# Zero points of the quantised layer: subtracted from the weights on the chip instead of corrected by extra products

## The chip, the cores and the metric

The program runs on the 8 cores of one Trainium2 chip. Each core takes 128 of the 1024 rows of x (two batches of 64) through all layers by itself; no core waits for another. The time is that of the slowest core, in microseconds (us) on the device. A core has TensorE (PE), VectorE (DVE), ScalarE (ACT), GpSimd (POOL) and SyncE (SP, which here only issues DMAs); each has its own instruction stream, and they wait for each other by semaphores. GpSimd also issues DMAs, among them all that convert a type on the way.

## The reference, cut to what matters

Eight layers, each added to x behind a layer norm: cross attention, a clustered linear layer, latent attention, a ranked linear layer, rotary attention, a gated feed-forward layer ("gated"), linear attention, and last a feed-forward layer with quantised weights ("quantised"). The last one is

```python
def dequantize(imatrix, scales, zeros, group_size, out_dtype):   # group_size 128
    rs = jnp.repeat(scales, group_size, axis=0)
    rz = jnp.repeat(zeros, group_size, axis=0)
    return ((imatrix.astype(rs.dtype) - rz.astype(rs.dtype)) * rs).astype(out_dtype)
gate_proj = dequantize(gate_w, gate_s, gate_z, ...)   # 512 x 1792; zeros, scales 4 x 1792
up_proj = dequantize(up_w, up_s, up_z, ...)           # 512 x 1792
down_proj = dequantize(down_w, down_s, down_z, ...)   # 1792 x 512; zeros, scales 14 x 512
x = x + jnp.dot(silu(jnp.dot(x, gate_proj)) * jnp.dot(x, up_proj), down_proj)
```

All integer weights and zero points lie in 0 to 15, so a weight, a zero point and their difference are exact in bf16.

## The kernel before

`Memory` holds what lives through all layers: x_own (the core's rows), xn (normalised), xT (turned), eight PSUM banks `m.ps` ("bank" in the profile), and `f3_w`, the quantised weights in bf16: per hidden tile t of 128 (14 of them) 512 columns each of gate, up and down. A layer is a `Phase` with one function per engine. The order on every engine is the order in which these functions write it: a list `schedule` of (step, index) says in which order a phase calls its steps, each engine takes the steps that concern it, and `beside` hooks put instructions of another layer in between. There is no scheduler.

The plain f32 weights come through `Stream` (L165), a ring of eight 512 KB pieces loaded by SP in the order of use. `f3_w` is loaded in seven pairs of tiles from int32 to bf16 by GpSimd (`load_weights`, L1514), one pair behind each of the first seven groups of the latent attention.

Quantised layer: x is split into three bf16 parts whose sum is x (L1556, L1558, L1612). For every hidden tile TensorE makes gate and up with the raw integers, 24 matmuls of 128 columns, one PSUM region per group of 128 inputs (L1690). VectorE scales the four gate groups by their column of scales and adds them up (L1624). ScalarE scales the four up groups (L1578), GpSimd adds them (L1532, L1534, L1536). ScalarE makes the silu (L1581), VectorE the hidden tile (L1637), which is split into three bf16 parts in turn (L1588, L1542, L1593, L1547), and TensorE multiplies these by the raw down weights (L1704). VectorE scales and adds the down products four tiles later, between its gate operations (L1647). The zero points come in by rank: per tile a product of -scale x zero with the group sums of x (L1676) is copied to `f3_gate_up` by ScalarE (L1569), and gate and up are added to that; for the down weights TensorE collects the group sums of the hidden tiles (L1696) and multiplies them once at the end by -scale x zero (L1710). -scale x zero is made by VectorE from small loads (`scale_zeros`, L1603), twice in the gated layer and once in the linear attention; GpSimd clears two of these tiles in the rotary attention (L1498), and SP loads them (L1510). The result is turned back by TensorE (L1713) and added to x (L1658).

Gated layer: TensorE makes gate and up in three chunks (512, 512 and 352 columns, L52), ScalarE the silu (L1278), VectorE the hidden chunk (L1296), TensorE turns it (L1327) and multiplies by the down weights (L1337). The normalisation behind each layer is a chain on VectorE: statistics (L103 to L105), 1/sqrt by three Newton steps of L95 and L99, and the scaling L113. `keep_running` (L219) repeats filler matmuls while TensorE waits for it. Linear attention, between gated and quantised layer, is L1412 to L1428 and another such normalisation.

## Time and profile before

| what | value |
|---|---|
| median of 3 runs | 400.26 us (400.14 to 400.44) |
| the profiled execution, its own time | 402.1 us |
| span of its slowest core (3), first to last instruction | 400.3 us (cores: 394.3 to 400.3) |
| busy, share of the span: PE / DVE / ACT / POOL | 88% / 50% / 29% / 17% |
| chain of waits: PE / DVE / ACT / issue / POOL | 76% / 12% / 5% / 4% / 2% |
| quantised layer: first L1690 to the end of the last add L1658 | 346.10 to 397.83 us |
| the same layer, 358 to 386 us: PE / DVE / ACT / POOL busy | 28.00 / 22.54 / 20.38 / 22.04 of 28.00 us |
| linear attention on the chain: L1439, and L1446 second half | 0.77 and 0.60 us |
| GpSimd's DMA queue (the seven pair loads) | 5.51 MB, 9.1% of 16 engines' span |
| share of the DMA engines busy, 308 to 320 / 320 to 346 us | 0.74 to 0.80 / 0.00 |

"Span" and all times of rows are within the profiled execution; comparing two kernels is done by the runs. An engine's busy share says how full it is on the average; the chain of waits says which engine's work was, at each moment, what the end waited for.

### The profile page before, as it was taken

The numbers are of one execution on the slowest core, as the hardware profiler recorded it, in microseconds if no ns is written. First come the engines' busy times: TensorE is split into PE (matmuls) and PEld (weight loads), VectorE is DVE, ScalarE is ACT, GpSimd is POOL, SyncE is SP. The second block draws the span as 40 slices with busy tenths as digits, with TensorE's granted clock in tenths as the row PEclk, the third lists the DMA queues.
The fourth block names the chain that finished last, engine by engine and source line by source line (L and its number), as shares of the span: only waits on it lengthen the run. The fifth ranks groups of instructions, "written<-read, shape, count | busy, mean of one in ns | idle before, by whom it ended". The sixth has DMA issues, their size and how long they took to land.

```text
span 400.3 us, 5142 instructions; the slowest of 8 cores (394.3 to 400.3 us)
## 1 busy us (share of the span) xinstructions
PE 353.2 (88%) x1739; PEld 220.9 (55%) x1739; DVE 200.9 (50%) x631; ACT 117.8 (29%) x345; POOL 69.5 (17%) x114
## 2 busy tenths in 40 slices
PE   0898779869999999988877999999889998789976
PEld 0698636556666656645434455555444544568854
DVE  6658534442553455344365455555240237378784
ACT  2545112142233223320102111112212110577761
POOL 2400000011011101100013111111000000177781
PEclk9999898998999999999898899999999998999997
DMA  7980127657999999995371996666546700000000
GB/s 191 269 285 1 49 72 247 201 139 155 241 196 274 273 246 235 273 247 185 112 215 33 241 273 210 208 208 210 170 145 162 264 0 0 2 3 2 2 2 26
DMA packets 20249, 62.75 MB, mean 157 GB/s; under 512 B 2858, under 2 KB 3754, under 8 KB 20216
## 3 DMA queue, kind: packets, MB, share of 16 engines
q1 hardware_dynamic: 18312, 56.84, 47.4%
q0 software_dynamic: 1904, 5.51, 9.1%
q8 instruction: 16, 0.26, 0.3%
q14 instruction: 17, 0.14, 0.1%
HBM read 67.58 MB, written 0.26 MB: 169 GB/s over the span
## 4 chain that ended last, share of the span: by engine, by line
PE 76%; DVE 12%; ACT 5%; issue 4%; POOL 2%; DMA 1%; DVEq 0%; ACTq 0%; POOLq 0%
PE bank L52 18%; PE bank L1109 13%; PE bank L1045 7%; PE bank L1100 4%; PE bank L1690 4%; PE bank L1072 4%; PE bank L796 3%; PE bank L1704 3%; PE bank L1053 2%; PE bank L1337 2%; PE bank L635 2%; PE bank L1676 2%; PE bank L1203 1%; PE bank L219 1%; PE bank L1083 1%
## 5 line engine op out<-in xcount | busy, mean ns | idle before, releaser
L52 PE MATMUL bank<-sb_weights,sb_x_normed_turned 128*128 128x512 f32 (+1 forms) x176 | 82.0, 603 | 2.1 <-ACT sb_x_normed_turned L233 2.1
L1109 PE MATMUL bank<-sb_weights,sb_heads 128*128 128x512 f32 x128 | 58.7, 594 | 0.8 <-DVE sb_heads L1010 0.8
L52 PEld LDWEIGHTS bank<-sb_weights,sb_x_normed_turned 128*128 128x128 f32 x176 | 32.3, 197 | 29.8 <-issue 25.5
L838 POOL TENSOR_TENSOR sb_probs<-sb_probs,sb_a_rtotal 128x256 f32<-128x256 f32 (+1 forms) x16 | 10.8, 672 | 202.3 <-DVE sb_a_rtotal L1001 202.3
L1109 PEld LDWEIGHTS bank<-sb_weights,sb_heads 128*128 128x128 f32 x128 | 23.1, 190 | 24.1 <-issue 23.0
L1045 PE MATMUL bank<-sb_weights,sb_a_kvT 128*128 128x256 f32 x128 | 28.9, 379 | 0.0
L883 ACT ACTIVATE sb_qT<-bank 128x512 f32<-128x512 f32 x16 | 9.6, 597 | 63.5 <-PE bank L1053 63.5
L1045 PEld LDWEIGHTS bank<-sb_weights,sb_a_kvT 128*128 128x128 f32 x128 | 24.2, 190 | 6.2 <-issue 3.3
L1624 DVE SCALAR_TENSOR_TENSOR sb_f_gate_up<-bank,sb_f_scales,sb_f_gate_up 128x128 f32<-128x128 f32 x56 | 19.4, 346 | 10.8 <-ACT sb_f_gate_up L1569 9.1
L1072 PEld LDWEIGHTS bank<-sb_kT,sb_qT 128*128 128x128 f32 x128 | 17.1, 198 | 10.8 <-issue 6.5
L1690 PE MATMUL bank<-sb_f_x_part,sb_f_w 128*128 128x128 bf16 x336 | 21.1, 219 | 0.0
L1072 PE MATMUL bank<-sb_kT,sb_qT 128*128 128x128 f32 (+1 forms) x128 | 17.2, 279 | 3.4 <-ACT sb_qT L883 1.7
L1690 PEld LDWEIGHTS bank<-sb_f_x_part,sb_f_w 128*128 128x128 bf16 x336 | 19.2, 98 | 1.3 <-DVE sb_f_gate_up L1624 0.7
L796 PE MATMUL bank<-sb_weights,sb_ctx_turned_own 128*128 128x256 f32 x64 | 17.3, 433 | 1.6 <-issue 1.6
L906 ACT ACTIVATE sb_probs<-bank,sb_a_nbias 128x128 f32<-128x128 f32 x32 | 11.3, 366 | 23.6 <-DVE sb_a_nbias L999 23.6
L1010 DVE COPY sb_heads<-bank 128x512 f32<-128x512 f32 x16 | 11.0, 686 | 14.2 <-PE bank L1100 14.2
L974 DVE TENSOR_REDUCE sb_a_mean_square<-sb_a_squares 128x6 f32<-128x768 f32 x8 | 7.6, 952 | 20.8 <-ACT sb_a_squares L875 20.8
L1647 DVE SCALAR_TENSOR_TENSOR sb_probs<-bank,sb_f_down_scales,sb_probs 128x128 f32<-128x128 f32 x52 | 16.8, 342 | 2.4 <-PE bank L1704 2.4
L998 DVE TENSOR_REDUCE sb_a_max<-bank 128x4 f32<-128x512 f32 x8 | 5.5, 692 | 23.4 <-PE bank L1072 23.4
L993 DVE TENSOR_TENSOR sb_probs<-sb_probs,sb_a_mask 128x256 f32<-128x256 f32 x8 | 3.4, 425 | 27.4 <-ACT sb_probs L900 27.4
L796 PEld LDWEIGHTS bank<-sb_weights,sb_ctx_turned_own 128*128 128x128 f32 x64 | 14.1, 223 | 5.1 <-issue 2.8
L1532 POOL TENSOR_TENSOR sb_qT<-sb_qT 128x256 f32<-128x256 f32 x7 | 5.1, 729 | 65.1 <-ACT sb_qT L1578 65.1
(270 smaller groups left out, 579.6 us busy)
## 6 DMA issues: line engine op xcount, KB each, us to landing
sb_weights<-in_a_w SPq DMA_DIRECT2D x80, 512.0 KB, 5.2
sb_f_w<-in_f_w POOLq DMA_DIRECT2D x7, 768.0 KB, 10.2
sb_weights<-in_f_down SPq DMA_DIRECT2D x5, 512.0 KB, 5.7
sb_weights<-in_f_gate SPq DMA_DIRECT2D x4, 512.0 KB, 4.3
sb_weights<-in_f_up SPq DMA_DIRECT2D x4, 512.0 KB, 4.1
sb_weights<-in_c_w SPq DMA_DIRECT2D x2, 512.0 KB, 9.5
sb_weights<-in_r_w SPq DMA_DIRECT2D x2, 512.0 KB, 8.9
sb_l_x_twice<-in_x SPq DMA_DIRECT2D x3, 256.0 KB, 5.5
```

The lines of the kernel that those rows point to most:

```text
L52: last = pe.matmul(ps, m.xT[:, k, :], w[:, i * width:(i + 1) * width], start=(k == 0), stop=(k == KT - 1))
L796: last = pe.matmul(m.ps[bank][:, c], m.ctxT_own[:, k, :], w[:, k * KV:(k + 1) * KV], start=(k == 0), stop=(k == KT - 1))
L906: last = act.activation(prob[:, j, :], s_ps[:, j * KEYS:(j + 1) * KEYS], ACT.Exp, bias=nb[:, j:j + 1], accum_out=tot[:, j:j + 1])
L1010: ve.tensor_copy(o[:, :, :, :].rearrange("p h b r -> p b h r"), src).then_inc(s_oc, 1)
L1045: last = pe.matmul(kv_ps[:, b * KV:(b + 1) * KV], rows, w[:, k * KV:(k + 1) * KV], start=(k == 0), stop=(k == KT - 1))
L1072: last = pe.matmul(s_ps[:, at * KEYS:(at + 1) * KEYS], qT[:, b, 2 * hp:2 * hp + 2, :].rearrange("p h r -> p (h r)"), kT[:, 0, b * C:(b + 1 ...
L1100: last = pe.matmul(o_ps[:, b * 256:(b + 1) * 256], lhs, rhs, start=True, stop=True)
L1109: last = pe.matmul(y_ps[:, :], o[:, h, :, :].rearrange("p b r -> p (b r)"), w[:, c], start=(g == 0 and h == 0), stop=(g == G - 1 and h == ...
L1624: gate = ve.scalar_tensor_tensor(a, g_ps[u][:, g * P:(g + 1) * P], sgu[:, 0, t, g:g + 1], a, ALU.mult, ALU.add)
L1647: ins = ve.scalar_tensor_tensor(a, ps, scale, a, ALU.mult, ALU.add)
L1690: last = pe.matmul(ps[u][:, g * P:(g + 1) * P], w[:, t, c:c + P], xp[i][:, g, :], start=(i == 0), stop=(i == PARTS - 1))
L1704: last = pe.matmul(d_ps[t % 2][:, k * P:(k + 1) * P], w[:, t, c:c + P], hp[i][:, u, :], start=(i == 0), stop=(i == PARTS - 1))
```

## The change

The correction products are gone: L1676, L1696, L1710 and L1569, L1536, `scale_zeros`, the memsets and the small loads that fed them, and xT in the quantised layer (the copy L1555). Instead, for each of the seven pairs of tiles, a row of 3072 zero points is loaded from int32 to bf16 into all 128 partitions (`load_zeros`, three buffers) and subtracted from the pair of `f3_w` in place (`subtract`), three pairs by VectorE, four by GpSimd. TensorE waits for a pair's subtraction before its first tile. The first gate group is now a plain scaling (no addend), the sum of up is read from `scaled`, and the closing product is a transpose.

```diff
@@ gated_feedforward
+    def gpsimd(pool):
+        pool.wait_ge(s_g, 1)
+        beside.gpsimd(pool)
+    ph.gpsimd = gpsimd
...
-        def down(c):
+
+        def gate(c):
             beside.beside(ve, c)
-        run(schedule, dict(up=up, down=down))
+        run(schedule, dict(gate=gate, up=up))
@@ quantised_feedforward
+    PAIRS, RING = QT // 2, 3
+    zeros = [m.sb(f"f3_zeros_{i}", [P, 2, W3], BF16) for i in range(RING)]
+    BY_VECTOR = (0, 2, 4)
...
+    def load_zeros(pool, i):
+        if i >= RING:
+            pool.wait_ge(*zeros_off(i - RING))
+        dst = zeros[i % RING][:, :, :].rearrange("p t n -> p (t n)")
+        pool.dma_start(dst, m.d["f3_zeros"][i:i + 1, :].to_broadcast([P, 2 * W3])).then_inc(s_wz[i], 16)
+
+    def subtract(eng, i):
+        pair = w[:, 2 * i:2 * i + 2, :]
+        eng.wait_ge(s_wz[i], 32)
+        eng.tensor_tensor(pair, pair, zeros[i % RING][:, :, :], ALU.subtract).then_inc(zeros_off(i)[0], 1)
...
-            pool.wait_ge(s_add, 3 * t + 2)
-            pool.tensor_tensor(acc[:, u, 1, :], acc[:, u, 1, :], scaled[u][:, 0, :], ALU.add).then_inc(s_add, 1)
...
-        act.activation(xT[:, :, :], src, ACT.Copy).then_inc(m.s_xT, 1)
         act.activation(xp[0][:, :, :], src, ACT.Copy).then_inc(s_parts, 1)
...
-            act.activation(acc[:, t % 2, :, :], corr_ps[:, 0:2 * P].rearrange("p (j t) -> p j t", j=2), ACT.Copy).then_inc(s_corrc, 1)
...
-                act.wait_ge(s_add, 3 * (t - 1))
+                act.wait_ge(s_hid, t - 1)
...
+                if g == 0:
+                    gate = ve.tensor_scalar(a, part, scale, None, ALU.mult)
...
-            if t % 4 == 0:
-                pe.wait_ge(s_w[t // 4], 16 * min(2, QT // 2 - t // 2))
+            if t % 2 == 0:
+                pe.wait_ge(*zeros_off(t // 2))
...
-            last = pe.matmul(m.ps[1][:, k * P:(k + 1) * P], out_acc[:, k, :], m.ident[:, :], start=False, stop=(k == KT - 1))
+            last = pe.transpose(m.ps[1][:, k * P:(k + 1) * P], out_acc[:, k, :], m.ident[:, :])
@@ build
+        def zeros_early(pool, g):
+            if g in (1, 3, 5):
+                quantised.load_zeros(pool, g // 2)
+        beside.beside = zeros_early
...
+        beside_gated.beside = lambda ve, c: quantised.subtract(ve, 2 * c)
+
+        def zeros_late(pool):
+            quantised.subtract(pool, 1)
+            quantised.load_zeros(pool, 4)
+            quantised.load_zeros(pool, 3)
+            quantised.load_zeros(pool, 5)
+            quantised.subtract(pool, 3)
+            quantised.load_zeros(pool, 6)
+            quantised.subtract(pool, 5)
+            quantised.subtract(pool, 6)
+        beside_gated.gpsimd = zeros_late
```

GpSimd, before, from the last group of the rotary attention into the quantised layer's first two tiles (L838 scales probabilities, L847 adds the rotated queries):

```order
L847 TENSOR_TENSOR sb_q_rows<-sb_a_q_cos,sb_a_q_sin 128x512
L838 TENSOR_TENSOR sb_probs<-sb_probs,sb_a_rtotal 128x128
L1532 TENSOR_TENSOR sb_qT<-sb_qT 128x256
L1534 TENSOR_TENSOR sb_qT<-sb_qT 128x128
L1536 TENSOR_TENSOR sb_f_gate_up<-sb_f_gate_up,sb_qT 128x128
```

The same place now; the DMAs are loads 4, 3 and 5, then 6, the subtractions 1, 3, 5 and 6, all between the start of the gated layer and the quantised one:

```order
L847 TENSOR_TENSOR sb_q_rows<-sb_a_q_cos,sb_a_q_sin 128x512
L838 TENSOR_TENSOR sb_probs<-sb_probs,sb_a_rtotal 128x128
L1526 TENSOR_TENSOR sb_f_w<-sb_f_w,sb_f_zeros 128x3072
L1520 DMA sb_f_zeros<-in_f_zeros 128x3072 x3
L1526 TENSOR_TENSOR sb_f_w<-sb_f_w,sb_f_zeros 128x3072
L1520 DMA sb_f_zeros<-in_f_zeros 128x3072
L1526 TENSOR_TENSOR sb_f_w<-sb_f_w,sb_f_zeros 128x3072 x2
L1541 TENSOR_TENSOR sb_qT<-sb_qT 128x256
L1543 TENSOR_TENSOR sb_qT<-sb_qT 128x128
```

GpSimd had nothing to do in the gated layer and the linear attention; it now has four subtractions and four loads there, and per tile one addition fewer (L1536).

VectorE, the gated layer before, from its row scale to the addition to x (f_hidden is the hidden chunk):

```order
L95 SCALAR_TENSOR_TENSOR sb_rsqrt_tmp<-sb_rsqrt_half,sb_ln_rstd 128x1
L99 SCALAR_TENSOR_TENSOR sb_ln_rstd<-sb_rsqrt_tmp,sb_ln_rstd 128x1
L1296 SCALAR_TENSOR_TENSOR sb_f_hidden<-bank,sb_ln_rstd,sb_f_silu 128x512 x2
L1296 SCALAR_TENSOR_TENSOR sb_f_hidden<-bank,sb_ln_rstd,sb_f_silu 128x352
L1603 SCALAR_TENSOR_TENSOR sb_f_scale_zero<-sb_f_zero,sb_f_scale_zero 4x1792 x2
L1301 TENSOR_TENSOR sb_x_own<-sb_x_own,bank 128x512
```

And now (L1301 is the hidden chunk here, L1307 the addition to x, L1526 the subtractions 0, 2 and 4):

```order
L99 SCALAR_TENSOR_TENSOR sb_ln_rstd<-sb_rsqrt_tmp,sb_ln_rstd 128x1
L1526 TENSOR_TENSOR sb_f_w<-sb_f_w,sb_f_zeros 128x3072
L1301 SCALAR_TENSOR_TENSOR sb_f_hidden<-bank,sb_ln_rstd,sb_f_silu 128x512
L1526 TENSOR_TENSOR sb_f_w<-sb_f_w,sb_f_zeros 128x3072
L1301 SCALAR_TENSOR_TENSOR sb_f_hidden<-bank,sb_ln_rstd,sb_f_silu 128x512
L1526 TENSOR_TENSOR sb_f_w<-sb_f_w,sb_f_zeros 128x3072
L1301 SCALAR_TENSOR_TENSOR sb_f_hidden<-bank,sb_ln_rstd,sb_f_silu 128x352
L1307 TENSOR_TENSOR sb_x_own<-sb_x_own,bank 128x512
```

Each hidden chunk of VectorE now stands behind a subtraction, and the third of these waits for load 4, which GpSimd issues behind its own first subtraction.

## Rows read from the trace of the kernel before

**Rows 1.** Chain of waits, one period of the last layer: start us, us, what.

```profile
365.12 0.63 PE bank L1676 x2
365.75 0.32 PE bank L1696 x2
366.07 0.78 PE bank L1704 x12
366.85 1.34 PE bank L1690 x24
```

**Rows 2.** Timeline, same period: start us, us, engine, instruction, [idle before <-releaser].

```profile
361.70 0.35 DVE L1624 SCALAR_TENSOR_TENSOR sb_f_gate_up<-bank,sb_f_scales,sb_f_gate_up 128x128 f32<-128x128 f32 x1 [0.57 <-ACT sb_f_gate_up L1569]
362.10 1.14 ACT L1578 ACTIVATE sb_probsT<-bank,sb_f_scales 128x128 f32<-128x128 f32 x4 [0.29 <-PE bank L1690]
363.32 0.73 POOL L1532 TENSOR_TENSOR sb_probsT<-sb_probsT 128x256 f32<-128x256 f32 x1 [0.50 <-ACT sb_probsT L1578]
363.78 0.42 DVE L1637 TENSOR_TENSOR sb_f_hidden<-sb_f_silu,sb_f_gate_up 128x128 f32<-128x128 f32 x1
...
364.29 0.39 ACT L1569 ACTIVATE sb_f_gate_up<-bank 128x256 f32<-128x256 f32 x1
...
364.77 0.35 DVE L1624 SCALAR_TENSOR_TENSOR sb_f_gate_up<-bank,sb_f_scales,sb_f_gate_up 128x128 f32<-128x128 f32 x1 [0.57 <-ACT sb_f_gate_up L1569]
...
365.07 0.43 POOL L1547 TENSOR_TENSOR sb_f_hidden_part<-sb_f_hidden_rest,sb_f_hidden_part 128x128 bf16<-128x128 f32 x1
```

**Rows 3.** Timeline, head of the last layer and its first tiles.

```profile
342.50 0.60 ACT L1555 ACTIVATE sb_x_normed_turned<-bank 128x512 f32<-128x512 f32 x1 [8.61 <-PE bank L227]
342.99 0.59 ACT L1556 ACTIVATE sb_f_x_part<-bank 128x512 bf16<-128x512 f32 x1
...
345.00 0.69 DVE L1612 TENSOR_TENSOR sb_f_x_part<-sb_q_rows,sb_f_x_part 128x512 bf16<-128x512 f32 x1 [0.70 <-ACT sb_f_x_part L1558]
...
346.10 1.51 PE L1690 MATMUL bank<-sb_f_x_part,sb_f_w 128*128 128x128 bf16 x24
...
347.65 1.14 ACT L1578 ACTIVATE sb_qT<-bank,sb_f_scales 128x128 f32<-128x128 f32 x4 [1.06 <-PE bank L1690]
...
348.81 1.28 ACT L1581 ACT_TABLE_LOAD   x1
...
352.22 0.46 DVE L1637 TENSOR_TENSOR sb_f_hidden<-sb_f_silu,sb_f_gate_up 128x128 f32<-128x128 f32 x1
...
358.57 0.35 DVE L1624 SCALAR_TENSOR_TENSOR sb_f_gate_up<-bank,sb_f_scales,sb_f_gate_up 128x128 f32<-128x128 f32 x1 [0.57 <-ACT sb_f_gate_up L1569]
```

**Rows 4.** Timeline, the closing product of the last layer.

```profile
395.94 1.16 PE L1713 MATMUL bank<-sb_ident,sb_probs 128*128 128x128 f32 x8 [0.17 <-DVE sb_probs L1647]
```

**Rows 5.** Line L1514 asked for, the weight loads of the last layer.

```profile
DMA to landing us min/median/max: 8.0/10.2/13.0
```

**Rows 6.** Timeline, gated layer: first gate chunk, last turn, normalisation behind it.

```profile
302.46 0.69 ACT L1278 ACTIVATE sb_f_silu<-bank,sb_ln_rstd 128x512 f32<-128x512 f32 x1 [1.53 <-PE bank L52]
...
325.04 0.49 PE L1327 MATMUL bank<-sb_ident,sb_f_hidden 128*128 128x128 f32 x3
...
331.34 0.22 DVE L95 SCALAR_TENSOR_TENSOR sb_rsqrt_tmp<-sb_rsqrt_half,sb_ln_rstd 128x1 f32<-128x1 f32 x1
```

**Rows 7.** Timeline, VectorE with two SBUF inputs beside GpSimd, two places.

```profile
4.79 1.26 POOL L381 TENSOR_TENSOR sb_l_ctx_split<-sb_l_ctx_twice,sb_l_ctx_split 64x512 fp32r<-64x512 f32 x1 [3.82 <-ACT sb_l_ctx_split L406]
4.92 1.15 DVE L95 SCALAR_TENSOR_TENSOR sb_rsqrt_tmp<-sb_rsqrt_half,sb_l_rstd 128x1 f32<-128x1 f32 x1
...
228.25 1.27 POOL L847 TENSOR_TENSOR sb_q_rows<-sb_a_q_cos,sb_a_q_sin 128x512 f32<-128x512 f32 x1 [1.08 <-DVE sb_a_q_sin L957]
228.29 1.31 DVE L967 TENSOR_TENSOR sb_a_k_sin<-sb_a_keys_values,sb_a_sin 128x64 f32<-128x64 f32 x1
```

**Rows 8.** Stretches: us, busy PE PEld DVE ACT POOL, granted clock, DMA, GB/s.

```profile
218.00:224.00 6.00, 5.94 (x16) 3.54 (x16) 1.46 (x4) 0.77 (x2) 0.34 (x1) 0.50 0.71 111
...
350.00:354.00 4.00, 2.94 (x31) 2.10 (x32) 2.48 (x7) 3.25 (x13) 2.60 (x6) 1.00 0.01 2
```

More of the change, by code:

```diff
@@ L1522, in quantised_feedforward @@
         schedule += [("last_parts", t - 2)] if 2 <= t <= QT + 1 else []
-        schedule += [("zero", t + 1)] if t + 1 < QT else []
         schedule += [("hidden", t - 1)] if 1 <= t <= QT else []
@@ L1623, in gate_up @@
             for g in range(KT):
-                gate = ve.scalar_tensor_tensor(a, g_ps[u][:, g * P:(g + 1) * P], sgu[:, 0, t, g:g + 1], a, ALU.mult, ALU.add)
+                part, scale = g_ps[u][:, g * P:(g + 1) * P], sgu[:, 0, t, g:g + 1]
+                if g == 0:
+                    gate = ve.tensor_scalar(a, part, scale, None, ALU.mult)
+                else:
+                    gate = ve.scalar_tensor_tensor(a, part, scale, a, ALU.mult, ALU.add)
                 gate.then_inc(s_acc, 1)
@@ L1661, in tensor @@
     def tensor(pe):
-        pe.wait_ge(m.s_xT, turned(7))
-        pe.wait_ge(s_small, 144)
-        for g in range(KT):
-            last = pe.matmul(misc_ps[0:UP + KT, 0:P], in_group[:, g, :], xT[:, g, :], start=(g == 0), stop=(g == KT - 1))
-        last.then_inc(s_xs, 1)
-        def zero(t):
-            if t == 0:
-                pe.wait_ge(s_xsc, 2)
-                pe.wait_ge(s_sz, 3)
-            else:
-                pe.wait_ge(s_corrc, t)
-            pe.matmul(corr_ps[:, 0:2 * P], sz[:, t * P:(t + 1) * P], xs[:, :, :].rearrange("p j t -> p (j t)"), start=True, stop=True).then_inc(s_corr, 1)
         def gate_up(t):
             u = t % 2
-            if t % 4 == 0:
-                pe.wait_ge(s_w[t // 4], 16 * min(2, QT // 2 - t // 2))
+            if t % 2 == 0:
+                pe.wait_ge(*zeros_off(t // 2))
             if t == 0:
@@ L1840, in lay_out @@
     d["f3_down_scales"] = c(q("down_s").reshape(QT, KT, P).transpose(2, 1, 0).reshape(P, -1))
-    for name in ("gate", "up", "down"):
-        d[f"f3_{name}_scale_rows"], d[f"f3_{name}_zero_rows"] = q(f"{name}_s"), q(f"{name}_z")
-    in_group = np.zeros((P, QT, UP + KT), f32)
-    for g in range(QT):
-        in_group[:, g, [g] + [UP + g] * (g < KT)] = 1.0
-    d["f3_in_group"] = in_group.reshape(P, -1)
+    zero_rows = lambda z: z.reshape(KT, QT, P).transpose(1, 0, 2).reshape(QT, D)
+    d["f3_zeros"] = np.concatenate([zero_rows(q("gate_z")), zero_rows(q("up_z")), q("down_z")], axis=1).reshape(QT // 2, -1)
     d["blocks"] = np.kron(np.eye(P // 8, dtype=f32), np.ones((8, 8), f32))
```

88 lines of the change are left out of this document (26 added, 62 removed).

## The prediction

> **What bounds the kernel now.** I read the page first, then the chain of waits over the last quarter, the timelines of the last layer and of the layers ahead of it, and last the places where VectorE and GpSimd run side by side. The chain of waits lies 76% on TensorE: everything else counts only where TensorE waits. In the last layer, the quantised one, a hidden tile costs TensorE four pieces in a row: 0.63 us zero product of gate and up (L1676), 0.32 us hidden sums (L1696), 0.78 us down product (L1704) and 1.34 us gate and up product (L1690), together 3.07 us; from tile 4 to the last gate product the chain holds nothing else [rows 1]. VectorE's L1624 also comes every 3.07 us, 361.70 and 364.77, and this is a second circle of the same length: eight operations of VectorE 0.26 us apart (2.08), hidden product L1637 0.42, then ScalarE's copy of the zero product L1569, and only then the next L1624 [rows 2]. Both circles lose a member by the change. Ahead of tile 4 the second circle and ScalarE's table load lead, and TensorE is partly idle [rows 3].
>
> **What goes in the last layer.** All times are of the profiled execution (402.1 us, span 400.3 us); the median of the runs shown is 400.26 us, and the difference is applied to that.
> (1) Head. The copy L1555 is gone, so x's first part starts at 342.50 for 342.99 and each step behind it 0.49 us earlier: L1612 ends at 345.20 for 345.69. TensorE no longer passes L1676 before its first L1690, which starts at 345.25 for 346.10 [rows 3]. Gain 0.85.
> (2) Tiles 0 to 3. L1578 of tile 0 starts at 346.80, takes 1.14, the table load 1.28 and the silu 0.31, with gaps 349.57; GpSimd's two sums are done before. So the first hidden product comes at 349.66 for 352.22 and tile 2's gate scaling at 350.15. Two tiles on, at about 2.35 and 2.0 us each (four dependent operations in 1.5, the hidden product in 0.46, waits), tile 4 begins at 354.5 for 358.57 [rows 3]. That is 4.07, less the 0.85 counted: gain 3.2.
> (3) Tiles 4 to 13, nine intervals. TensorE's own work falls to 0.78 + 1.34 = 2.12 us. VectorE's circle is 2.08 + 0.42 = 2.50. A third circle binds slightly later. From the start of L1578 it is 1.22 us to GpSimd's L1532 and 1.75 more to L1547, of which L1536 takes 0.5 that goes; L1547 0.43, 0.06 to TensorE, 0.78 and 1.34 there, 0.04 to L1578 again: 5.12 us over two tiles, 2.56 each [rows 1, 2]. I take 2.56 (range 2.45 to 2.65): 9 x 0.51 = 4.6.
> (4) Tail. Without L1696 and L1536 the last down product starts about 1.0 us earlier. The closing product, eight records in 1.16 us, becomes a transpose with half as many: 0.6 [rows 4]. ScalarE's L1578 will stand some 0.3 us further behind VectorE than now, and the tail inherits that. Gain 1.3.
> Sum: 0.85 + 3.2 + 4.6 + 1.3 = 9.95, say 10.0 us (8.5 to 11).
>
> **What goes elsewhere.** GpSimd's two memsets in the rotary attention held up L847, but TensorE was itself busy to the point where L847 ended: nothing, at most 0.7. SP issues seven small loads fewer, ahead of a weight stream that TensorE did not wait for: nothing. VectorE's scalings of the zeros lay beside TensorE's products or behind the normalisation: nothing.
>
> **What is added.** Seven pairs of tiles each get a load of zeros and a subtraction of 128x3072 bf16. A load writes as many bytes as a weight load, which takes 10.2 us from issue to landing (8.0 to 13.0) [rows 5] and, by the share of GpSimd's queue in the table (9.1% of the span over seven), 0.091 x 400.3 / 7 = 5.2 us of all sixteen engines. Loads 0 to 2 are issued in the rotary attention, where GpSimd waits for VectorE between L838 and L847 and TensorE is fed in advance: hidden. The subtraction is in no row. On VectorE the nearest is L1612, 512 columns in 0.69 us [rows 3]: at most 6 x 0.69 = 4.1 us, perhaps half. Three stand ahead of L1296, each time in six idle microseconds: hidden, if their data are there. On GpSimd 0.43, 0.73 and 1.26 us at 128, 256 and 512 columns (L1547, L1532, L381) [rows 2, 7] make about 2.09 ns a column, 1.26 + 2560 x 2.09 ns = 6.6 us; bounds 3.3 (bf16 at double rate) and 10. I take 6.6, since L1547 writes bf16 and has no gain from it.
>
> **GpSimd's timetable.** It starts when the first gate chunk is done, at 302.45 [rows 6]. Subtraction 1 ends at 309.1. Load 4 is issued until 309.9 and lands at 319.3; behind it VectorE's subtraction 4 and L1296 end by 324.0, and TensorE turns that chunk at 325.04 [rows 6]: in time. Load 3 is behind load 4 in the queue and lands 5.2 us later, 324.5 (320.1 if it took no time of its own, 327.3 if load 4 takes 13.0). Subtraction 3: 324.5 to 331.1. Load 6 is issued until 331.9. Subtraction 5: 331.9 to 338.5. Load 6 lands at 339 to 341, and subtraction 6 is over when the last layer first asks GpSimd for a sum.
>
> **What that stands beside.** From 331.34 VectorE runs the chain of L95 and L99 and then L113, 1.9 us, the normalisation behind the gated layer [rows 6]; TensorE only repeats filler products. L95 and L99 take two inputs from SBUF. Rows 7 show what GpSimd does to such operations: the very L95, 0.22 us long, takes 1.15 at 4.92 while GpSimd's L381 runs from 4.79 to 6.05; L967 takes 1.31 and ends with L847. VectorE does not slow down, it stands until GpSimd's instruction ends. (L1624, which reads one bank and one SBUF tensor, keeps its 0.35 beside GpSimd [rows 2].) Here that instruction lasts 6.6 us. While load 6 is issued VectorE gets the first L95, L99 and L95 done, then it stands from 331.9 to 338.5: cost 6.6. With load 3 at 320.1 subtraction 5 ends at 334.1: cost 2.8. With load 3 at 327.3, 2.6 of subtraction 3 and 6.6 of subtraction 5: cost 9.2, and up to 2.1 by subtraction 6 in the next normalisation. TensorE is idle meanwhile, and after a pause its granted clock can read 0.50 for 6 us [rows 8]; linear attention's 0.77 and 0.60 us on the chain (table) would then double: 0 to 1.4, I take 0.9.
> The Trainium skill says the same of these ports: by "SBUF — State Buffer", section "Who interferes with whom", the pair of ports is an exclusive lock, and a VectorE instruction with two SBUF inputs is blocked by a GpSimd instruction that reads SBUF until it is over. By that rule the 6.6 us are paid in full; if the two merely shared bandwidth, the time would be near 391. Rows 7 agree with the rule.
>
> **The sum.** -10.0 + 6.6 + 0.9 = -2.5, and 400.26 - 2.5 = **397.8 us**. Own range 395.3 to 400.3.
>
> **Rivals.**
> A, the subtractions are out of the way in time: load 3 lands near 320, or bf16 halves GpSimd's time and subtraction 5 is over by 331. Then 0 to 2.8 is paid: 390.3 to 393, named at 391. For it: a landing can take 8.0 [rows 5], and no row shows GpSimd reading bf16. Against: L1547.
> B, slower: load 3 lands behind 327, because loads 4, 3 and 5 meet the gated layer's weights, or a subtraction takes 8 us and more. VectorE stands twice in one normalisation and perhaps again in the next: 9.2 + 2.1 + 1.4 - 10.0 = +2.7, **403.0**. It decides once more than 9.1 us are lost beside the 0.9. For it: landings up to 13.0. Against: the weight stream ends near 320.
> C, the clock: with 2.12 us of work in 2.56 (83%), and less in tiles 0 to 3, TensorE is granted half speed in the last layer as in 218 to 224. For six microseconds a tile then takes 4.24 us for 2.56: 2.4 us and the way back, 401. Against: 1.00 at 350 to 354 with TensorE 74% busy [rows 8].
> D, the change removes work but the tiles still come every 3.07 us, by a circle I did not see: 397.8 + 4.6 = 402.4.
>
> **Chances.** Forecast 0.50, A 0.22, B 0.16, C 0.07, D 0.05. The range 390.5 to 402.8 cuts A's lower end and half of B. What a measurement of this kernel can tell from no change is about 0.2%, so 399.46 to 401.06 is "same". Of the forecast's 0.50, 0.43 is below that and 0.07 in it; A is below; B and D are above; C has 0.04 in it and 0.03 above. Faster 0.65, same 0.11, slower 0.24.
>
> **What would show it.** L1690 starting every 2.5 to 2.6 us in tiles 4 to 13, and the last layer, from its first L1690 to the last add, about 9 us shorter. A subtraction of 6.6 us on GpSimd. One L95, L99 or L113 behind the gated layer with a duration of microseconds that ends with a GpSimd subtraction. No wait of TensorE ahead of the turn at 325. I am wrong if that normalisation keeps its 2 us, if subtraction 3 is over before 326 or begins behind 328, or if the granted clock falls inside tiles 2 to 13.

## The result: 2.4% slower, and where it went

The changed kernel takes 411.95 us (median of 9 runs, 408.56 to 449.76) beside 400.81 us for the kernel before on the same chip. The ratio is 1.0241, 95% interval 1.0207 to 1.0274. (Some runs of either kernel have the cores of one die at a lower granted clock throughout; ratios, here and below, leave those out, medians do not.) The prediction said 397.8 us, with 402.8 at the upper end and 0.24 for slower. It was wrong, in the sign too.

The profiled execution took 409.91 us. The page of its slowest core, 4: span, busy time, the chain of waits, three groups of instructions, and DMA issues (KB each, median us from issue to landing):

```profile
span 408.1 us, 4960 instructions; the slowest of 8 cores (402.0 to 408.1 us)
PE 344.4 (84%) x1669; PEld 215.4 (53%) x1669; DVE 205.3 (50%) x631; ACT 111.8 (27%) x327; POOL 89.3 (22%) x109
...
PE 67%; DVE 12%; DMA 6%; ACT 6%; issue 4%; POOL 3%; DVEq 0%; ACTq 0%; POOLq 0%
...
L1526 POOL TENSOR_TENSOR sb_f_w<-sb_f_w,sb_f_zeros 128x3072 bf16<-128x3072 bf16 x4 | 23.9, 5987 | 36.2 <-DMA sb_f_zeros<-in_f_zeros 18.9
...
L1666 PE MATMUL bank<-sb_f_x_part,sb_f_w 128*128 128x128 bf16 x336 | 22.2, 228 | 2.9 <-DVE sb_f_x_part L1599 2.9
L1343 PE MATMUL bank<-sb_weights,sb_f_hiddenT 128*128 128x512 f32 (+1 forms) x22 | 16.0, 873 | 8.5 <-DMA sb_weights<-in_f_down 7.8
...
sb_f_zeros<-in_f_zeros POOLq DMA_DIRECT2D x7, 768.0 KB, 12.8
sb_weights<-in_f_down SPq DMA_DIRECT2D x5, 512.0 KB, 19.9
```

The chain of waits holds 6% of DMA, the gated layer's down weights, where it held 1%. L1343, which was L1337 and waited for no weights, has been idle 7.8 us for them, and they need 19.9 us from issue to landing where the page of before has 5.7. The timeline of TensorE in the gated layer (start us, us, instruction, idle before it and who ended it):

```profile
316.63 1.88 PE L1343 MATMUL bank<-sb_weights,sb_f_hiddenT 128*128 128x512 f32 x4
323.14 3.78 PE L1343 MATMUL bank<-sb_weights,sb_f_hiddenT 128*128 128x512 f32 x4 [4.63 <-DMA sb_weights<-in_f_down]
329.56 3.75 PE L1343 MATMUL bank<-sb_weights,sb_f_hiddenT 128*128 128x512 f32 x4 [2.64 <-DMA sb_weights<-in_f_down]
333.88 3.78 PE L1343 MATMUL bank<-sb_weights,sb_f_hiddenT 128*128 128x512 f32 x4 [0.57 <-DMA sb_weights<-in_f_down]
```

The stretches that hold these rows (us, busy PE PEld DVE ACT POOL, granted clock, DMA share, GB/s):

```profile
312.00:316.00 4.00, 4.00 (x15) 2.57 (x14) 0.04 (x1) 0.81 (x2) 0.00 (x0) 1.00 0.94 134
316.00:320.00 4.00, 2.51 (x10) 1.05 (x8) 0.00 (x0) 0.60 (x1) 0.00 (x0) 1.00 0.98 167
320.00:324.00 4.00, 0.86 (x1) 0.50 (x2) 2.25 (x2) 0.00 (x0) 0.00 (x0) 0.70 1.05 222
324.00:328.00 4.00, 2.92 (x4) 0.67 (x2) 0.00 (x0) 0.00 (x0) 0.73 (x1) 0.50 0.99 201
328.00:332.00 4.00, 2.44 (x3) 1.17 (x4) 0.00 (x0) 0.00 (x0) 4.00 (x1) 0.50 0.95 252
```

The DMA engines are full from 308 to 332, where before they stood at 0.74 to 0.80 until 320 and at 0.00 behind it. TensorE waits, its granted clock falls within the first wait (0.70 in 320 to 324) and stands at 0.50 until 336, and four product records that took 1.88 us take 3.78. From the first L1278 (300.92) to the add of x (341.82) the gated layer needs 40.90 us; before it was 26.59 (302.46 in [rows 6] to 329.05). On the eight cores it is 37.9 to 41.6 now, and 26.58 or 26.59 before.

Behind it, the normalisation. Timelines of VectorE and GpSimd:

```profile
341.19 5.99 POOL L1526 TENSOR_TENSOR sb_f_w<-sb_f_w,sb_f_zeros 128x3072 bf16<-128x3072 bf16 x1 [1.06 <-DMA sb_f_zeros<-in_f_zeros]
...
344.12 3.08 DVE L95 SCALAR_TENSOR_TENSOR sb_rsqrt_tmp<-sb_rsqrt_half,sb_ln_rstd 128x1 f32<-128x1 f32 x1
347.23 0.16 DVE L99 SCALAR_TENSOR_TENSOR sb_ln_rstd<-sb_rsqrt_tmp,sb_ln_rstd 128x1 f32<-128x1 f32 x1
347.42 0.22 DVE L95 SCALAR_TENSOR_TENSOR sb_rsqrt_tmp<-sb_rsqrt_half,sb_ln_rstd 128x1 f32<-128x1 f32 x1
```

The first L95, 0.22 us long in [rows 6], takes 3.08 and ends when GpSimd's subtraction does. That is the pattern of [rows 7], and it costs 2.86 us. On the other cores this L95 takes 2.4 to 4.7, on core 0 hardly (0.43).

The last layer gained what was forecast, nearly. The chain of waits over two tiles (start us, us, what), which answers to [rows 1]:

```profile
377.96 0.05 issue
378.01 0.84 PE bank L1677 x12
378.85 1.35 PE bank L1666 x24
380.20 0.04 issue
380.24 1.14 ACT sb_probsT L1574 x4
381.38 0.07 issue
381.45 0.74 POOL sb_probsT L1541
382.19 0.07 issue
382.26 0.46 POOL sb_probsT L1543
382.71 0.40 POOL sb_f_hidden_part L1554
383.11 0.05 issue
383.15 0.84 PE bank L1677 x12
```

From 378.01 to 383.15 the chain passes one product step of TensorE, then ScalarE's scaling, GpSimd's two sums and its part of the hidden tile, and is back: 5.14 us for two tiles. This is the third circle of the prediction (5.12), and it binds.

The account of the slowest core of each, after against before: start of the gated layer 1.54 earlier (within the spread of the cores), gated layer +14.31, from the add of x to the end of the next L113 (second normalisation) 15.94 for 12.24, +3.70, from there to TensorE's transposes L227 -0.39, and from there to the end of the last add 47.70 for 55.97, -8.27. Sum +7.81; the spans differ by 7.8.

### The profile page after: what moved, and what is told of

Read it like the earlier page. It is cut to its first block, busy times and chain, and to the rows that moved or that the text cites. A ratio compares the mean times of both kernels' runs of the same rounds, so it can differ in the third digit from the quotient of the medians.

```text
span 408.1 us, 4960 instructions; the slowest of 8 cores (402.0 to 408.1 us)
## 1 busy us (share of the span) xinstructions
PE 340.6 (83%) x1669; PEld 215.1 (53%) x1669; DVE 206.2 (51%) x631; ACT 111.7 (27%) x327; POOL 89.1 (22%) x109
## 3 DMA queue, kind: packets, MB, share of 16 engines
q1 hardware_dynamic: 18080, 56.41, 45.6%
q0 software_dynamic: 2912, 11.01, 17.3%
HBM read 78.16 MB, written 0.26 MB: 192 GB/s over the span
## 4 chain that ended last, share of the span: by engine, by line
PE 66%; DVE 14%; DMA 6%; ACT 6%; POOL 4%; issue 4%; DVEq 0%; ACTq 0%
PE bank L52 17%; PE bank L1109 13%; PE bank L1045 7%; DMA sb_weights<-in_f_down 6%; PE bank L1100 4%; PE bank L1072 4%; PE bank L796 3%; PE bank L1053 3%; PE bank L1666 2%; PE bank L635 2%; DVE sb_rsqrt_tmp L95 2%; PE bank L1677 2%; PE bank L1343 2%; ACT sb_probsT L1574 1%; PE bank L1083 1%
## 5 line engine op out<-in xcount | busy, mean ns | idle before, releaser
L52 PE MATMUL bank<-sb_weights,sb_x_normed_turned 128*128 128x512 f32 (+1 forms) x176 | 83.0, 609 | 2.1 <-ACT sb_x_normed_turned L233 2.1
L838 POOL TENSOR_TENSOR sb_probs<-sb_probs,sb_a_rtotal 128x256 f32<-128x256 f32 (+1 forms) x16 | 10.7, 672 | 199.9 <-DVE sb_a_rtotal L1001 199.9
L1526 POOL TENSOR_TENSOR sb_f_w<-sb_f_w,sb_f_zeros 128x3072 bf16<-128x3072 bf16 x4 | 24.0, 5989 | 35.3 <-DMA sb_f_zeros<-in_f_zeros 19.6
L1666 PE MATMUL bank<-sb_f_x_part,sb_f_w 128*128 128x128 bf16 x336 | 23.4, 234 | 3.1 <-DVE sb_f_x_part L1599 2.9
L1666 PEld LDWEIGHTS bank<-sb_f_x_part,sb_f_w 128*128 128x128 bf16 x336 | 22.0, 106 | 3.5 <-issue 3.1
L1343 PE MATMUL bank<-sb_weights,sb_f_hiddenT 128*128 128x512 f32 (+1 forms) x22 | 14.2, 782 | 10.3 <-DMA sb_weights<-in_f_down 9.6
L1677 PE MATMUL bank<-sb_f_hidden_part,sb_f_w 128*128 128x128 bf16 x168 | 13.4, 238 | 8.6 <-POOL sb_f_hidden_part L1554 8.2
L796 PE MATMUL bank<-sb_weights,sb_ctx_turned_own 128*128 128x256 f32 x64 | 17.9, 442 | 1.9 <-issue 1.9
L1010 DVE COPY sb_heads<-bank 128x512 f32<-128x512 f32 x16 | 11.0, 687 | 14.2 <-PE bank L1100 14.2
L847 POOL TENSOR_TENSOR sb_q_rows<-sb_a_q_cos,sb_a_q_sin 128x512 f32<-128x512 f32 x8 | 10.1, 1260 | 34.6 <-DVE sb_a_q_sin L957 34.6
```

Source lines behind the costliest of these rows:

```text
L52: last = pe.matmul(ps, m.xT[:, k, :], w[:, i * width:(i + 1) * width], start=(k == 0), stop=(k == KT - 1))
L796: last = pe.matmul(m.ps[bank][:, c], m.ctxT_own[:, k, :], w[:, k * KV:(k + 1) * KV], start=(k == 0), stop=(k == KT - 1))
L1343: last = pe.matmul(y_ps[:, :], hT[0:rows, b, :], w[0:rows, cols], start=(b == 0), stop=(b == len(blocks) - 1))
L1526: eng.tensor_tensor(pair, pair, zeros[i % RING][:, :, :], ALU.subtract).then_inc(zeros_off(i)[0], 1)
L1666: last = pe.matmul(ps[u][:, g * P:(g + 1) * P], w[:, t, c:c + P], xp[i][:, g, :], start=(i == 0), stop=(i == PARTS - 1))
L1677: last = pe.matmul(d_ps[t % 2][:, k * P:(k + 1) * P], w[:, t, c:c + P], hp[i][:, u, :], start=(i == 0), stop=(i == PARTS - 1))
```

## Experiments

Two theories stood at the start. D: the late loads of zeros share the DMA engines with the gated layer's down weights. G: the subtractions themselves disturb the gated layer. The first four kernels tell them apart.

**1. The late loads left out.**

```diff
         def zeros_late(pool):
             quantised.subtract(pool, 1)
-            quantised.load_zeros(pool, 4)
-            quantised.load_zeros(pool, 3)
-            quantised.load_zeros(pool, 5)
             quantised.subtract(pool, 3)
-            quantised.load_zeros(pool, 6)
             quantised.subtract(pool, 5)
             quantised.subtract(pool, 6)
...
```

This kernel leaves out the zeros of pairs 3 to 6: their subtractions take what stands in the buffers (the line that lets them start is not shown).

> Left out: the four loads of zeros that GpSimd issues beside the gated layer (pairs 3 to 6); their subtractions still run, on stale zeros. Theory D (the loads of zeros take the DMA engines from the gated layer's down weights, TensorE waits 7.8 us and then works at half clock): the gated layer, from its first gate chunk on ScalarE to the add of x, falls from 40.9 to about 26.6 us, TensorE waits for no down weights, subtractions 3, 5 and 6 follow subtraction 1 directly and end near 325, ahead of the normalisation at 329, so that its first L95 is short again; 411 - 14.3 - 2.9 = about 394 us, and down to 391 if the half clock at the head of the last layer goes too. Theory G (GpSimd's subtractions themselves slow the gated layer, by the SBUF port or otherwise): they still run there, one behind another, and the time stays above 405.

Measured: 392.0 us, ratio 0.9817 (0.9724 to 0.991). The gated layer takes 26.58 or 26.59 us on all cores, TensorE waits for no down weights, and no L95 is long. GpSimd's subtractions ran back to back beside the gated layer, and cost it nothing. That is theory D.

**2. All loads, no subtraction.** `tensor_tensor(...)` of `subtract` becomes a `sem_inc`, and the late loads start at the second gate chunk. This kernel leaves the zeros in the weights.

> Left out: all seven subtractions; every load of zeros stays, the late ones issued at the second gate chunk, which stood at 307.8 where loads 4 and 3 stood at 307.3. Theory D: the gated layer still takes about 40 us and its down weights land as late as after the change (19.9 us instead of 5.7); only the 2.9 us at the first L95 behind the gated layer go: 411 - 3 = about 408 us. Theory G: the gated layer is back at 27 us and the time at 391 to 395.

Measured: 409.45 us, ratio 1.0239 (1.0163 to 1.0315). The gated layer takes 36.5 to 44.4 us, mean 40.4, as in the change (40.4), and no L95 is held. G falls. The total is not 3 us below the change's, but that lies within the intervals. The traces show the 3 us: the stretch from the add of x to the end of the second L113 takes 12.2 us in the mean of the cores, and 15.2 in the change.

**3. One part of the change alone, in the kernel before.**

```diff
+    idle = [m.sb(f"f3_zeros_{i}", [P, 2 * W3], BF16) for i in range(3)]
+    def load_idle(pool):
+        for i in range(3):
+            pool.dma_start(idle[i][:, :], m.d["f3_zeros"][i:i + 1, :].to_broadcast([P, 2 * W3])).then_inc(s_idle, 16)
...
+        beside_gated.gpsimd = quantised.load_idle
```

> The kernel before, which does all its own work, with three loads of zeros (128 x 3072 each, into tiles that nothing reads) issued by GpSimd at the second gate chunk of the gated layer, and nothing else of the change. Theory D: its gated layer grows from 26.6 to between 36 and 41 us and TensorE waits 6 to 8 us for down weights: 400.5 + 10 to 14 = 410 to 415 us. Theory G: 400 to 402 us.

Measured: 415.7 us, ratio 1.0385 (1.0315 to 1.0456). The gated layer takes 35.3 to 42.8 us. The waits of TensorE on the slowest core, 0 (line, who is waited for, us in total, times, longest):

```profile
PE bank L1342 <- DMA sb_weights<-in_f_down: 8.7, 2, 7.8
PE bank L1342 <- ACT sb_f_hiddenT L1283: 0.6, 1, 0.6
```

The total is 15 us above before, just over the 410 to 415 that D said: three loads that nobody needs do it. Theory D is shown from both sides.

**4. How the queues share: shorter rows.**

```diff
+        n = 1 if i < RING else 3
+        for j in range(n):
+            cols = slice(j * 2 * W3 // n, (j + 1) * 2 * W3 // n)
-        pool.dma_start(dst, m.d["f3_zeros"][i:i + 1, :].to_broadcast([P, 2 * W3])).then_inc(s_wz[i], 16)
+            pool.dma_start(dst[:, cols], m.d["f3_zeros"][i:i + 1, cols].to_broadcast([P, 2 * W3 // n])).then_inc(s_wz[i], 16)
...
```

> The change as it is, with each of the four late loads cut into three of 1024 columns, so that one row of zeros reads 4096 bytes as a row of weights does, instead of 12288. Theory P (a DMA engine alternates between the two queues packet by packet, so that with packets of three times the bytes the zeros get about three quarters of it): the shares become even, the down weights land in 10 to 13 us instead of 19.9, TensorE waits 2 to 5 us instead of 7.8: 403 to 408 us. Rival Q (only the sum of the bytes counts, whatever the packets): 410 to 412 us, as the change.

Measured: 409.37 us, ratio 1.0205 (1.0135 to 1.0274). In total that can't be told from the change, and my number was missed. In the gated layer the edit did what P says: the down weights of the slowest core need 13.5 us to land, and TensorE waits 4.6 us for them. The DMA queues from 307 to 330 us (packets, MB written, time of the packets as a share of 16 engines; q0 carries GpSimd's loads, q1 SP's). The change:

```profile
q0 software_dynamic: 395, 2.23, 59.7%
q1 hardware_dynamic: 559, 1.95, 36.3%
```

With three short rows for each long one:

```profile
q1 hardware_dynamic: 926, 3.10, 49.5%
q0 software_dynamic: 698, 1.28, 41.3%
```

With 16 engines for 23 us these shares are 0.56 us a packet of zeros and 0.24 one of the stream in the change (59.7% of 368 over 395, 36.3% of 368 over 559), and 0.22 and 0.20 with the rows cut. The packets of zeros to one of the stream stay about the same, 0.71 and 0.75. While both queues have work, from 312 to 328 us, it is nearly one to one: 320 to 306 in the change, 601 to 607 with the rows cut. So the queues take turns by packets, and the long row gets the longer turn. SP's queue moves 3.10 MB instead of 1.95. The Trainium skill states that an engine goes round its queues and changes only between packets ("DMA: Bandwidth & Descriptors", section "Queues, rings and completion order"); the rows here agree. The gated layer falls to 30.0 to 32.4 us on all cores, mean 31.4, nine less than in the change. Most of it is lost again, because the zeros now land later: from the add of x to the end of the second L113 it is 21.8 us in the mean, for 15.2 in the change. GpSimd and VectorE of the slowest core, 7:

```profile
335.11 5.98 POOL L1529 TENSOR_TENSOR sb_f_w<-sb_f_w,sb_f_zeros 128x3072 bf16<-128x3072 bf16 x1 [20.98 <-DMA sb_f_zeros<-in_f_zeros]
...
349.54 5.98 POOL L1529 TENSOR_TENSOR sb_f_w<-sb_f_w,sb_f_zeros 128x3072 bf16<-128x3072 bf16 x1 [0.48 <-DMA sb_f_zeros<-in_f_zeros]
```
```profile
337.08 4.03 DVE L95 SCALAR_TENSOR_TENSOR sb_rsqrt_tmp<-sb_rsqrt_half,sb_ln_rstd 128x1 f32<-128x1 f32 x1
...
349.63 5.90 DVE L99 SCALAR_TENSOR_TENSOR sb_ln_rstd<-sb_rsqrt_tmp,sb_ln_rstd 128x1 f32<-128x1 f32 x1
```

Subtraction 3 meets the first normalisation (2.1 to 5.1 us on the cores) and subtraction 6 the second (5.2 to 6.0). My expectation left out that these loads, served more slowly, push the subtractions into both normalisations.

**5. The removal alone.** Every load of zeros and every subtraction is left out, so the zeros stay in the weights.

> Left out: every load of zeros and every subtraction; what is left of the change is the removal. The removal alone was forecast at 8 to 10 us: 390 to 393 us, a ratio to before of 0.975 to 0.980. If the three early loads in the rotary attention and the seven subtractions cost nothing where they meet nobody, this equals the run without the late loads, whose ratio was 0.982, within 1 us; if they cost, it is 2 to 4 us below it.

Measured: 392.52 us, ratio 0.9795 (0.973 to 0.986), the same as experiment 1. So the removal is worth 8 us. Three early loads and seven subtractions that meet nobody cost nothing that the ratios can tell (their difference is known to some 4.5 us), and nothing that the traces show: in both kernels the gated layer takes 26.6 us and the stretch behind it 12.1 on every core.

**6. The late loads behind the weights.**

```diff
             quantised.subtract(pool, 1)
+            for n in (m.stream.at["f2_down2_0"], m.stream.at["f2_down2_1"]):
+                pool.wait_ge(m.stream.loaded[n % RAW], 16 * (n // RAW + 1))
             quantised.load_zeros(pool, 4)
...
```

> The change with the late loads of zeros issued only when the gated layer's last two pieces of down weights have landed (about 320). Theory D: TensorE waits for no down weights, the gated layer takes 26.6 us again; but load 4 lands near 326, load 3 near 330 and load 6 after 340, so that subtraction 3 holds VectorE in the normalisation at 331 (2 to 5 us, as in the change) and subtraction 6 another small instruction in the normalisation behind the linear attention at 343 (up to 6 us, as with the small packets): 391.5 + 4 + 3 to 6 = 397 to 403 us. Rival (the loads cost the same wherever they stand): 408 to 412 us.

Measured: 417.45 us, ratio 1.0405 (1.0344 to 1.0467), outside every number expected. The gated layer takes 34.3 to 38.0 us. The waits of TensorE from 300 to 372 us on the slowest core, 0, and VectorE's subtraction 4:

```profile
PE bank L1445 <- ACT sb_v_rows L1418: 12.7, 1, 12.7
PE bank L1333 <- DVE sb_f_hidden L1301: 8.9, 1, 8.9
```
```profile
329.36 1.76 DVE L1526 TENSOR_TENSOR sb_f_w<-sb_f_w,sb_f_zeros 128x3072 bf16<-128x3072 bf16 x1 [18.18 <-DMA sb_f_zeros<-in_f_zeros]
```

I had overlooked that VectorE's subtraction 4 stands ahead of its hidden chunk L1301: it waited 18.2 us for load 4, and TensorE's turn L1333 waited 8.9 us behind it, with no DMA in its own row. The other row is the normalisation, where two subtractions in a row held VectorE 6.4 and 5.9 us. So "behind the weights" is no place for these loads either, with three buffers.

**7 and 8. Seven buffers, all loads in the rotary attention.** `RING = 7`, loads 0 and 1 in the first group, 2 to 6 in the third to seventh. Subtractions first on the change's engines, then all on VectorE (three, two, two ahead of the hidden chunks).

> All of the change's work, with seven buffers of zeros instead of three, all seven loads issued in the rotary attention (two in its first group, one each in its third to seventh), and the subtractions on the engines of the change (pairs 0, 2, 4 on VectorE, the others on GpSimd, one behind another from the first gate chunk on). Theory D: no load meets the gated layer, GpSimd is through at 325, ahead of the normalisation: as without late loads, 391 to 393.5 us. Rival E (the seven loads, 5.2 us of all DMA engines each in 70 us whose share is already 0.65 to 0.95, delay the rotary attention's weights): 395 to 400 us, with TensorE waiting for weights in the rotary attention.

> As the kernel with seven buffers, but all seven subtractions on VectorE, in its idle time ahead of the three products of hidden chunks (three, two and two; 1.76 us each). Nothing of GpSimd can then hold VectorE: the same 391 to 393 us as with both engines if the subtractions end ahead of each hidden chunk; 1 us less than it if the mutual slowing of the two engines (3.5 to 4.1 us on VectorE, up to 7.5 us on GpSimd in the run without late loads) cost anything; 394 to 396 if the three first ones push the first hidden chunk out.

Measured: 401.28 us, ratio 0.9988 (0.9954 to 1.0022), and 400.27 us, ratio 0.9971 (0.9939 to 1.0004). The gated layer takes 26.6 us in both, but the gain is gone: rival E. TensorE waits for weights in the rotary attention on every core, 0.7 to 7.6 us in all. Slowest core of the first, 7, its waits in the rotary attention and the stretches in it:

```profile
PE bank L1109 <- DMA sb_weights<-in_a_w: 4.6, 2, 3.7
```
```profile
240.00:260.00 20.00, 19.89 (x71) 10.22 (x70) 10.15 (x25) 3.90 (x10) 4.49 (x7) 1.00 1.01 210
260.00:280.00 20.00, 17.11 (x62) 8.56 (x60) 9.72 (x25) 3.51 (x9) 3.50 (x6) 1.00 1.01 207
```

The share before was 0.66 in both stretches. Three loads in this layer are free (no core of the change waits for a weight there), seven are not.

**9 and 10. Three loads at 56 us, four in the rotary attention.** Three of the seven buffers are kept from the start of the kernel, so that they can be loaded before the latent attention.

```diff
...
-            for layer in layers:
+            first.gpsimd(pool)
+            pool.wait_ge(m.stream.loaded[RAW - 1], 16)
+            for i in range(3):
+                quantised.load_zeros(pool, i)
+            for layer in layers[1:]:
                 layer.gpsimd(pool)
```

> All of the change's work, with seven buffers of zeros, of which three are loaded near 29 us, when the DMA engines of the kernel before stand at a share of 0.00 to 0.27 from 32 to 48 us, and four in the rotary attention (its first, second, fourth and sixth group); all subtractions on VectorE in the gated layer. Theory D: nothing meets a stage that waits for its weights: the ratio of the kernels without zeros or without late loads, 0.980 to 0.982, so 392 to 394 us. If the fourth load of the rotary attention alone is too much for it: 395 to 398.

> The same loads, with the subtractions of pairs 1, 3, 5 and 6 on GpSimd from the first gate chunk on (pairs 0, 2, 4 on VectorE). They take up to 7.5 us each when VectorE subtracts too, but end by 329: within 0.3% of the kernel with all of them on VectorE. 2 to 4 us slower if the last of them reaches into the normalisation behind the gated layer on some cores.

> The kernel with seven buffers and all subtractions on VectorE once more, beside the two above. Its three first loads stood at about 57 us, not at 29, as the piece of weights that they wait for lands only then. The ratio of 0.977 again, 0.974 to 0.981.

Measured with all subtractions on VectorE: ratio 0.977 (0.9711 to 0.9828), and once more 0.980 (0.9752 to 0.9849); the six runs behind these ratios took 391.0 to 395.4 us. The loads went out at 56.28, not at 29, since the piece they wait for landed only then; it cost nothing. With both engines only one run can be compared, 392.36 us, so there is no ratio and the question between the two is open. The kernel with all subtractions on VectorE beats both: it does all of the change's work, and has no new wait in the gated layer, both normalisations and the rotary attention. VectorE of its slowest core, 1:

```profile
297.88 5.10 DVE L1526 TENSOR_TENSOR sb_f_w<-sb_f_w,sb_f_zeros 128x3072 bf16<-128x3072 bf16 x3
304.18 0.75 DVE L1301 SCALAR_TENSOR_TENSOR sb_f_hidden<-bank,sb_ln_rstd,sb_f_silu 128x512 f32<-128x512 f32 x1 [1.20 <-PE bank L52]
304.84 3.42 DVE L1526 TENSOR_TENSOR sb_f_w<-sb_f_w,sb_f_zeros 128x3072 bf16<-128x3072 bf16 x2
```

Three subtractions take 5.10 us, and VectorE is still idle 1.20 us ahead of the hidden chunk.

**11. The price of the hold by itself.** In that kernel the subtraction of pair 6 goes to GpSimd, which waits for the last down product (`pool.wait_ge(s_y, len(chunks))`).

> The kernel with seven buffers and all subtractions on VectorE, but the subtraction of pair 6 given to GpSimd and begun when the gated layer's last down product is done, so that it meets the whole normalisation and no load of weights is late. Theory L (a small instruction of VectorE that starts beside GpSimd's subtraction ends only with it): one L95, L99 or L113 of 2 to 5.5 us on each core and the normalisation 2 to 5.5 us longer: 395 to 398 us, a ratio 0.005 to 0.014 above that of the kernel with seven buffers. The prediction had 6.6 us for this, the whole length of a subtraction; 5.99 us less what VectorE does beside it before (2.3 us from the add of x to the first L95 in the change) gives 3.7. Rival (no hold; the long L95 is another thing): the same time as with seven buffers, and no such row.

Measured: 397.14 us, ratio 0.9878 (0.9844 to 0.9912), against 0.980 for the kernel without it on the same chip: 3 us by the ratios, and 4.5 in the traces, as shown below. On all eight cores the first L95 takes 3.75 to 3.77 us, and nothing else is held. Timeline of the slowest core, 5:

```profile
327.80 0.69 DVE L1307 TENSOR_TENSOR sb_x_own<-sb_x_own,bank 128x512 f32<-128x512 f32 x1 [10.46 <-PE bank L1343]
327.84 6.00 POOL L1526 TENSOR_TENSOR sb_f_w<-sb_f_w,sb_f_zeros 128x3072 bf16<-128x3072 bf16 x1 [43.76 <-PE bank L1343]
330.09 3.77 DVE L95 SCALAR_TENSOR_TENSOR sb_rsqrt_tmp<-sb_rsqrt_half,sb_ln_rstd 128x1 f32<-128x1 f32 x1
```

The add L1307 (one bank, one SBUF tensor) keeps its 0.69 us beside the same subtraction; L95, with two SBUF inputs, ends 0.02 us behind it. From the add to the end of the second normalisation's L113 it is 16.63 us for 12.09: 3.54 of hold, and 1.0 behind it, where the granted clock reads 0.50 from 336 to 340 and L1445 takes 2.29 us for 1.25.

**12 and 13. What the half clock costs.** Filler products of `keep_running` stand ahead of three pieces of down weights in the change, 8, 5 and 3 of them, then 4, 3 and 1.

> The change, with idle products of TensorE (0.47 us each at full clock) ahead of three pieces of down weights, 8, 5 and 3 of them, 7.5 us in all, about what TensorE waited there (4.6, 2.6 and 0.6 us). Theory H (the half clock of 322 to 340 comes from the wait before it, and costs only what comes behind the last late piece, since that piece lands no earlier): the granted clock stays at 1.00 through the gated layer, which falls from 40.9 to about 37.5 us, and the time from 411 to 407 or 408. Rival I (all 6.5 us that products took longer at half clock are lost to it): 34.5 us for the layer and 404 to 405 in all. Rival J (the clock falls for another reason): no change or 2 us slower.

> The run with filled waits had fillers of 0.88 us each, 14.2 us in all, twice what was meant: its clock stayed at 1.00, its gated layer took 40.3 us. Here half of them, 4, 3 and 1 (7.0 us). Theory H (the last late piece of down weights lands no earlier, so the half clock costs only what stands behind it): clock 1.00, the gated layer 37 to 38 us, 407 to 408 us in all, a ratio near 1.015. Rival I (the half clock costs all of the 6.5 us): 34 to 35 us, ratio near 1.007. Rival J (too short a filler lets the clock fall all the same): 40 to 42 us and the time of the change.

Measured: 410.82 us, ratio 1.0227 (1.0158 to 1.0296), and 410.58 us, ratio 1.0226 (1.0187 to 1.0266); the change is at 1.0241. In the first, each filler took 0.88 us instead of the 0.47 that I had read from a row of four records, two products. So 14.2 us of filler stood in for 14.3 us of loss, and the gated layer took 40.3 us on every core. It shows one thing: with TensorE at work through the late weights, the granted clock reads 1.00 in every stretch from 312 to 344. In the second the layer took 36.5 to 41.1 us, mean 38.1: 2.3 us less than in the change, as H has it (37 to 38), and not 6 less (I). TensorE's last wait for down weights, on core 0:

```profile
333.27 1.98 PE L1344 MATMUL bank<-sb_weights,sb_f_hiddenT 128*128 128x512 f32 x4 [1.80 <-DMA sb_weights<-in_f_down]
```

In both kernels this piece is issued 10.3 us into the layer and TensorE waits for it on every core, so the speed of what stands ahead of it costs the end nothing. What the half clock costs stands behind it, from the start of these products to the add of x: 5.83 us on the six cores of this run whose clock stayed at 1.00, and 7.2 to 7.9 in the change (10.1 on core 0). So the half clock costs the layer 1.4 to 2.1 us on seven cores and 4.3 on core 0, 2.0 in the mean. In the total nothing came back: the layer ends earlier against the same subtractions, and the first L95 behind it takes 3.9 to 5.5 us (L99 5.8 on one core) where the change has 2.4 to 4.7.

## The prediction, step by step

- **The step that failed: the late loads' price to others, which stood at nothing.** The timetable of the loads themselves nearly held: load 4 was issued at 307.3 for 309.9 and landed at 320.1 for 319.3, load 3 landed at 327.2 for 324.5 and load 6 at 341.1 for 339 to 341. I worked out that a load takes 5.2 us of all sixteen engines and used it only to delay the next load. My own table of before has the share of the DMA engines at 0.74 to 0.80 from 308 to 320, that is 12 x 0.78 = 9.3 us of weights. With 3 x 5.2 = 15.6 us of zeros in the same queues that makes 24.9 us from 308, so 333; the trace of after has them full until 332. The down products, from 317 on, consume these weights. The missing term measured +14.3 us in the gated layer (experiments 1, 2 and 3), of which 7.8 are waits and the rest is products at half clock. Had the clock held, only 2.1 of it would have come back on that core, as the last late piece lands no earlier (experiment 13).
- **Rival B named the meeting and priced the wrong side.** "Loads 4, 3 and 5 meet the gated layer's weights" stands there as a reason for late zeros and a hold of VectorE, 403.0 us, with "the weight stream ends near 320" against it. That stream ended near 320 only because nothing shared its engines. B's condition came true on the slowest core (load 3 landed at 327.2, behind 327), but VectorE did not stand twice in one normalisation, since the whole normalisation came later. The falsifier "no wait of TensorE ahead of the turn at 325" was the right one to write: it came out false.
- **VectorE behind GpSimd, +6.6 us: mechanism right, size off.** A long L95 that ends with a GpSimd subtraction is there on seven of eight cores, for +2.86 on the slowest; alone and full, it is +3.54 (experiment 11). The subtraction takes 5.99 us, not 6.6, and VectorE passes add, statistics and five small operations (2.3 us) beside it before the first instruction that is held. My 6.6 had the subtraction begin when VectorE was already in the chain of L95 and L99, so that its whole length was paid. The lower bound, 2.8, was met by accident: the normalisation came 13 us later (344.12 for 331.34), with subtraction 6 in place of 5. In experiments 4 and 6 holds of 5.2 to 6.4 us do occur. By the Trainium skill, "SBUF — State Buffer", section "Who interferes with whom", the shared pair of ports is an exclusive lock, and a VectorE instruction with two SBUF inputs contends for it with a GpSimd instruction that reads SBUF; the end of L95 0.02 us behind GpSimd's subtraction agrees (experiment 11).
- **Head, -0.85:** from L227 to the first product of the layer 3.50 us for 4.24, -0.74.
- **Tiles 0 to 3, -3.2: mis-sized.** From the first product to VectorE's first operation on tile 4 it is 10.64 us for 12.47, -1.83. Tiles 1 to 3 follow at 2.13, 2.10 and 2.28 us, tile 4 only at 3.19. The down product of tile 0 stands ahead of tile 4's products on TensorE, and waits for GpSimd's last part of the first hidden tile, which came late behind ScalarE's table load and GpSimd's sums of tiles 1 and 2:

```profile
370.04 0.43 POOL L1554 TENSOR_TENSOR sb_f_hidden_part<-sb_f_hidden_rest,sb_f_hidden_part 128x128 bf16<-128x128 f32 x1
...
370.53 0.84 PE L1677 MATMUL bank<-sb_f_hidden_part,sb_f_w 128*128 128x128 bf16 x12 [1.94 <-POOL sb_f_hidden_part L1554]
```

  My count of four dependent operations a tile had no GpSimd in it.
- **Nine intervals, -4.6:** from tile 4 to tile 13 372.08 to 395.35, 2.585 us each for 3.07, -4.37. The circle through ScalarE and GpSimd that I called the third is the one that binds.
- **Tail, -1.3:** from VectorE's first operation on tile 13 to the end of the last add 10.29 for 11.62, -1.33.
- **Half clock in the linear attention, 0.9:** 0.84 (15.94 for 12.24, less 2.86), and 1.0 in experiment 11.
- **Loads 0 to 2 in the rotary attention, hidden:** yes, three are; experiments 7 and 8 show that four more are not.
- **VectorE's subtraction, "at most 4.1, perhaps half":** 1.76 us alone; 3.48 for the one beside GpSimd's, which stood until that ended.
- **The clock inside tiles 2 to 13:** on the slowest core it reads 0.69 at 361 to 365 and 0.88 to 369, in the first tiles, then 1.00 to 397. On five of the eight cores it also fell inside these tiles, which the prediction named as a sign of being wrong: it reads 0.50 on core 1 from 363 to 366, on core 2 from 366 to 369 and on core 0 from 371.2 to 374.4, each time where tiles 3 and 4 run. Before, it reads 1.00 from 350 to 384 on every core. So rival C came in small, for some three microseconds and not in the steady tiles. It is a part of what tiles 0 to 3 lack: tile 4 starts 11.6 us behind the first product on cores 1 and 2, and 10.6 on the slowest. How large a part stays open, as no core of the change was without such a stretch.
- **The removal:** it is worth 8.3 us in the trace of the last layer and 8 in the runs (experiment 5), for 10.0 forecast.
